# The last store of the second encoder in each half goes from ScalarE's queue to SyncE's

### What does this kernel compute?

```python
def enc(W1, b1, g, be, W2, b2):                  # twice: "er" and "ei"
    h = gelu(_ln(x @ W1.T + b1, g, be))          # x: 1024 x 2048
    return (h @ W2.T + b2).reshape(Bsz, N, D)    # N = 4, D = 512
sr, si = enc(er...), enc(ei...)
qr = heads(sr @ Wq_r.T + bq_r)                   # and qi, kr, ki, vr, vi
...                                              # attention over N, Wo, int_W, phases, measurement
z = gelu(_ln(amp @ post_W.T + post_b, ...))
h = relu(concatenate([z, r_x], 1) @ W_top1 + b_top1)
y = relu(h @ W_top2 + b_top2) @ W_top3
```

### What does the change do?

SyncE issues the store behind all the loads of a half's second encoder, after it has waited for the last unit's split and for the last block's move to `stage`; ScalarE issues it no more. The other stores stay with ScalarE. In SyncE's program the loads of the next half, or `load_s(0)` after the second half, stand behind the new store.

```diff
@@ SyncE: end of the loop body of a half, behind the loads of encoder e
                         for s in range(RAW):
                             load(stream_before(half, e) + (U_X if e else 0) + g * RAW + s,
                                  w_units[e, g * RAW + s], s)
+                    if e == 1:
+
+                        sp.wait_ge(split_done, stream_before(half, e) + U_X + U_PASS)
+                        sp.wait_ge(s_evac, half * (2 * OC) + 2 * OC + 1)
+                        sp.dma_start(s_T[e, bass.ds(half * BT, BT), :, KD - 1, N - 1, :].rearrange("t p b -> p t b"),
+                                     stage[(KD - 1) % 2][:, :].rearrange("p (t b) -> p t b", t=BT)).then_inc(st_out[(KD - 1) % 2], 16)
@@ ScalarE: end of the loop body of a half
                                 store_s(og * 4 - 1, og - 1, KD - 1)
                             else:
                                 store_s(og * 4 + q - 1, og, q - 1)
-                    if e == 1:
-                        store_s(OC - 1, N - 1, KD - 1)
```

### Where does the old version spend its time?

One profiled execution on the slowest core, in us unless ns is written; L12 is line 12 of the kernel. 1 busy time (PEld: TensorE's weight loads), 2 busy tenths in 40 slices (PEclk: granted clock), 3 DMA queues, 4 the chain that ended last, 5 costly groups with the idle time before them and its releaser, 6 DMA issues. The chain is left out here.

```text
span 3342.7 us, 35941 instructions
## 1 busy us (share of the span) xinstructions
PE 3071.1 (92%) x13096; PEld 2310.1 (69%) x13096; DVE 1345.8 (40%) x1732; ACT 1052.7 (31%) x1304; POOL 1419.5 (42%) x606
## 2 busy tenths in 40 slices
PE   8999999998999999999999997999999777777588
PEld 6878888787887888787888886888864333333243
DVE  3140011400132001401788887233216777777731
ACT  1231112321222111322888884343321111111122
POOL 3434444453443444364212123333334666666630
PEclk9999999999999999999999998999999888888889
DMA  4223332342333333253101012322241000001000
GB/s 165 101 98 120 120 105 99 119 158 98 103 102 114 120 107 103 98 171 119 45 32 44 31 45 69 95 72 78 75 158 38 26 20 25 25 25 66 25 32 0
DMA packets 135046, 271.36 MB, mean 81 GB/s; under 512 B 10529, under 2 KB 76321, under 8 KB 134050
## 3 DMA queue, kind: packets, MB, share of 16 engines
q1 hardware_dynamic: 93938, 240.44, 21.2%
q10 hardware_dynamic: 39984, 29.52, 2.7%
q0 software_dynamic: 1024, 0.07, 0.0%
HBM read 232.24 MB, written 37.75 MB: 81 GB/s over the span
## 5 line engine op out<-in xcount | busy, mean ns | idle before, releaser
L832 POOL TENSOR_TENSOR w_lo<-raw,w_hi 128x1024 fp32r<-128x1024 f32 x272 | 653.4, 2402 | 870.3 <-ACT w_hi L457 756.8
L457 ACT ACTIVATE w_hi<-raw 128x1024 fp32r<-128x1024 f32 x224 | 237.5, 1061 | 939.2 <-PE ps L295 939.0
L293 PE MATMUL ps<-w_hi,x_lo 128*128 128x512 f32 x1024 | 400.9, 392 | 25.7 <-POOL w_lo L832 23.5
L293 PE MATMUL ps<-hT_hi,w_lo 128*128 128x512 f32 x1024 | 405.9, 396 | 17.4 <-DVE hT_lo L978 12.7
L295 PE MATMUL ps<-hT_hi,w_hi 128*128 128x512 f32 x1024 | 400.6, 391 | 0.0
L294 PE MATMUL ps<-hT_lo,w_hi 128*128 128x512 f32 x1024 | 400.5, 391 | 0.0
L294 PE MATMUL ps<-w_lo,x_hi 128*128 128x512 f32 x1024 | 400.3, 391 | 0.0
L295 PE MATMUL ps<-w_hi,x_hi 128*128 128x512 f32 x1024 | 400.1, 391 | 0.0
L1554 PE MATMUL ps<-int_b,at_t 128*128 128x512 f32 x512 | 235.6, 623 | 84.4 <-ACT at_t L700 84.4
L999 DVE TENSOR_TENSOR h<-ps,b1row 128x512 f32<-128x512 f32 x64 | 39.7, 683 | 640.6 <-PE ps L295 640.6
L1034 DVE TENSOR_SCALAR stage<-ps,colt 128x512 f32<-128x512 f32 x64 | 48.1, 751 | 614.9 <-PE ps L295 614.9
(11 more groups left out here) (149 smaller groups left out, 5584.8 us busy)
## 6 DMA issues: line engine op xcount, KB each, us to landing
raw<-in_w_units SPq DMA_DIRECT2D x272, 512.0 KB, 3.5
raw<-s_T SPq DMA_DIRECT2D x64, 512.0 KB, 4.1
s_T<-stage ACTq DMA_DIRECT2D x64, 256.0 KB, 2.3
at_T<-out_st SPq DMA_DIRECT2D x64, 256.0 KB, 2.3
at_t<-at_T SPq DMA_DIRECT2D x32, 512.0 KB, 3.2
raw<-in_x_units SPq DMA_DIRECT2D x24, 512.0 KB, 3.5
h<-in_x_units ACTq DMA_DIRECT2D x8, 512.0 KB, 10.3
b1row<-in_b ACTq DMA_DIRECT2D x16, 256.0 KB, 3.4
```

Source lines behind the costliest of these rows:

```text
L293: pe.matmul(out, ll, rh, start=start, stop=False)
L457: act.activation(w_hi[u_slot(u, static)][:, :], raw[static % RAW][:, :], ACT.Identity).then_inc(hi_done, 1)
L832: pool.tensor_tensor(lo, raw[slot][:, :].rearrange("p (k b) -> p k b", k=2) if len(lo.shape) == 3 else raw[slot][:, :], hi.bitcast(F32), A ...
```

### How long did it take before?

| what | before |
|---|---|
| median of 3 runs | 3341.87 us (3340.99 to 3343.88) |
| span of the profiled execution | 3342.7 us |
| TensorE matmuls | 3071.1 us busy, 92% |
| GpSimd | 1419.5 us, 42% |
| VectorE | 1345.8 us, 40% |
| ScalarE | 1052.7 us, 31% |
| DMA, mean over the span | 81 GB/s |

### What happened to the run time?

Change in run time: +0.15%.

| what | before | after |
|---|---|---|
| median | 3342.04 us (17 runs, 3340.74 to 3344.33) | 3346.16 us (17 runs, 3343.75 to 3352.7) |
| ratio | | 1.0015 (95% interval 1.0008 to 1.0022) |
| TensorE pause ahead of the second half | 9.81 us | 11.05 us |
| TensorE pause ahead of the first projection | 4.94 us | 9.84 us |
| span of the profiled execution | 3342.7 us | 3342.7 us |

The account below looks back on a forecast made before the run. TensorE was taken to bound both encoders, pausing where the change acts only at the two ends of a half. Losses of 2.2 + 4 = 6.2 us gave 3348.1 us, range 3345.0 to 3351.5.

Parts of the forecast that it names:

- The second end of a half: Before the first projection: load issued only near 1570.5, behind the store, landing 3.5 to 4.1 us later; 4 us lost.
- The first end: Before the second half's first matmul: loads wait behind the store, matmul at 799.4 against 797.22; 2.2 us lost.
- ScalarE's jump and its activation table load: First end: with the store off ScalarE, its 3.65 us jump and 1.28 us table load pass while TensorE works.
- The prediction's way to the other side: SyncE's jump costs nothing, first end gains 1.4 us, second loses that or less; 3341.5 us, no slower than before.
- The clock: After each pause, the matmuls at the lower clock stay about as many as before.
- ScalarE's idle time of 3.65 us: First end, from store done at 788.75 to table load at 792.40: most likely the jump to the loop's start.

### Why was the prediction right in its sum and wrong in three steps?

**The sum.** The prediction was 3348.1 us, 6.2 us slower, just within 0.2%; measured were 3346.16 us, with a ratio of 1.0015 (1.0008 to 1.0022), which is 5.0 us slower. The main cause was named rightly: the store on SyncE stands ahead of the loads that the next stage starts with, and it must wait for the end of the half, so those loads lose their head start. Two runs show it, both with SyncE's loop over the halves written out. With SyncE's wait alone, and the stores left on ScalarE, the kernel took 3347.42 us, 5.0 us over the kernel before (3342.44 beside it); with SyncE's stores put behind the same four loads it took 3327.19 us, 16.5 us less than with the stores ahead of them and the loop written out too (3343.65). That the forecast sum still came within about 1 us is in part luck: at the first end two steps missed in opposite directions, and a smaller loss there and in the clock stands against a larger one at the second end.

**The second end of a half**, forecast as 4 us lost, lost 4.9: TensorE's pause went from 4.94 to 9.84 us. The step was right and its size a little low. The load was said to land 3.5 to 4.1 us after its issue, up to 1 us more behind the store; ScalarE could start on it after 4.85 us. Four loads of 512 KB and a store went out together, and DMA was busy at shares of 0.89 to 1.02 until ScalarE had begun to split them.

**The first end**, forecast as 2.2 us lost, lost 1.24 (pause 9.81 to 11.05 us). Here two of the steps were wrong, in opposite directions.

- SyncE, once its store is issued, was taken to need the same 3.65 us as ScalarE to jump back to the start of its loop before it issues the next load. It needed 0.84 us (785.44 to 786.28), and 0.05 with the loop written out. The 3.65 us were ScalarE's, and one engine's jump was taken as the price of another's.
- ScalarE's jump and its activation table load were to pass while TensorE still works. The jump did, the table load did not. It began only at 790.27, when the load had landed, and its 1.28 us stayed in the chain. Beside that, ScalarE went on 3.99 us after the load's issue in place of 3.5. With the stores behind the loads the table load began at 778.54, 5.9 us ahead of the last move: it stands behind the wait for the data, so it is hidden only if the data are early.

Against the start of the last block's move to `stage` the forecast put the first matmul of the second half at 11.95 us (787.45 to 799.4); it came at 11.01 (784.08 to 795.09). SyncE's cheap jump took off 2.8 us, the table load put back 1.28 and the landing 0.5. The prediction's way to the other side, that SyncE's jump costs nothing and the first end then gains 1.4 us, had its condition nearly met and still failed: the table load and the later landing ate that gain.

**The clock**, the third step that missed, was forecast to cost as much as before. It cost about 1.0 us less: 17 matmuls ran at the lower clock behind the two pauses where there had been 22. That is the difference between the pauses, 6.1 us longer together, and the 5.0 us measured.

**ScalarE's idle time of 3.65 us** was put down to the jump back to the start of its loop. The traces bear this out. They record the branch itself: in the kernel before it is over at 788.89 us and ScalarE's next instruction starts at 791.92, 3.03 us later. In the change the same gap is 2.85 us (774.86 to 777.71) and passes while TensorE works. With the stores left on ScalarE and SyncE only waiting, so that SyncE's four loads use DMA at the same time, it is 4.70 us, in the one execution traced. The Trainium skill, page "Runtime: NRT & Kernel Launch", section "Instruction fetch mechanics", says that a taken branch to a page of instructions outside the current window has to fetch that page by DMA before the engine goes on. The traces agree with that. In each of the eight traces of this case a DMA packet of 8 KB that is marked as instructions (queue q14) starts inside ScalarE's gap, and ScalarE's next instruction starts 1.5 to 1.6 us behind the packet's start: 790.36 and 791.92 in the kernel before, 787.18 and 788.72 with SyncE only waiting. There the packet itself starts 3.2 us behind the branch, elsewhere 1.3 to 1.5. That the packet is ScalarE's is inferred from these times, since the record doesn't name the engine. SyncE's branch has no such gap: 0.19 us to its next instruction. For the 1.28 us of the table load, the Trainium skill, page "ScalarE: Activation LUTs", section "What ACT_TABLE_LOAD costs", gives about 1283 ns, and the trace agrees.

**What stays open.** Five of the first 17 times of the change lie at 3351 to 3352.7 us, some 6 us over the others, which no time of the kernel before does. They belong to no trace taken here. Writing out SyncE's loop took 2.2 us off the kernel before, a ratio of 0.9993 with an interval (0.9984 to 1.0003) that no change at all would fit too. With SyncE only waiting, the median lies 3 us over what its trace accounts for, and no slower execution of it was traced.

### What carries over to other kernels?

A queue's order is a dependency. Before an instruction that waits for the end of a stage goes into a queue, look at what stands behind it: if those are the loads of the next stage, they lose the whole lead they had, here up to four units, and the next stage's first work waits for their landing under the burst, here 4 to 5 us. Put such a store behind the prefetches instead; that one shift turned 5 us lost into 15 us gained (some 2 of them may be the written-out loop's), and where it left a pause of 1.26 us the clock did not fall either, which was worth another 2 us at that end alone (9 matmuls at 0.2 us).

### What did the runs show of the hardware that was not expected?

- From the branch at the end of its loop's body to its next instruction ScalarE takes 2.85 to 3.05 us in seven traces, SyncE in the same program 0.19 us. With the instructions around the branch it is 3.6 and 0.8 us from the last DMA issue ahead of it to the next work.
- ScalarE's is not constant: it was 4.70 us in one trace, while DMA moved 156 and then 358 GB/s.
- The table load is issued behind the wait for the data of the activation that needs it, so late data put 1.28 us more on the chain than their own lateness: table loads began at 790.27 with late data and at 778.54 with early ones.
- A pause of 1.26 us left the granted clock at 2.4 GHz (share 1.00 in the windows behind it); pauses of 3.4 us and more were followed by matmuls at 1.2 GHz, 6 of them behind 3.43 us and 6 to 13 behind the longer ones. A longer pause doesn't mean more of them: 13 behind 4.94 us and 10 behind 9.84.
- Behind a pause of 1.48 us in the second encoder of the second half, which both traces have, the granted clock fell for a moment in the trace of the kernel before (share 0.57 from 1402 to 1406 us) and not in that of the change. The encoder took 385.94 us with the fall and 385.07 without.
